# A GNN node update: two of three scaled neighbour sums go to ScalarE, VectorE scales the first and adds over 512 columns

## What was changed

VectorE's three passes over a group's sums, four instructions of 128 columns each, are replaced. VectorE multiplies the first sum by its weight in one instruction over 512 columns, ScalarE multiplies the second and third in eight instructions of 128 columns into a new tile (part), and VectorE adds the two parts to hn in two instructions of 512 columns. The additions are a stage of their own (add_up) behind the norm's scales and the own rows. ScalarE's new stage (weigh) is the first of its step.

```diff
--- before.py
+++ after.py
@@ -1653,6 +1653,8 @@
             wsum = S.sb("wsum", [P, TPG, 3])
             winv = S.sb("winv", [P, TPG, 3])
             wnode = S.sb("wnode", [P, TPG, 3])
+            part = S.sb("part", [P, 2, TPG, 2, D])
+            parted = S.sem("parted")
             hn = S.sb("hn", [P, 2, TPG, D])
             h1t, hnt, ut, h2t = (S.sb(n, [P, 2, ROWS]) for n in ("h1t", "hnt", "ut", "h2t"))
             x2, h2, t2 = (S.sb(n, [P, 2, TPG, D]) for n in ("x2", "h2", "t2"))
@@ -1714,19 +1716,18 @@
                         ready(v, w_inv, g)
                         third = nsc[:, g, S_THIRD, :] if isinstance(g, int) else nsc[:, bass.ds(g, 1), S_THIRD, :]\
                             .rearrange("p o k -> p (o k)")
+                        passed(v, parted, g)
                         v.tensor_tensor(wnode[:, :, :], winv[:, :, :], bc(third, 3), ALU.mult).then_inc(w_there, 1)
                         ready(v, w_there, g)
                         freed(v, n_turned, g)
-                        for k in range(TPG):
-                            ins = v.tensor_scalar(hn[:, u, k, :], sums[:, u, k, 0:D], wnode[:, k, 0:1], None, ALU.mult)
-                        ins.then_inc(hn1, 1)
-                        for j, (before_, after_) in ((1, (hn1, hn2)), (2, (hn2, hn_there))):
-                            ready(v, before_, g)
-                            for k in range(TPG):
-                                ins = v.scalar_tensor_tensor(out=hn[:, u, k, :], in0=sums[:, u, k, j * D:(j + 1) * D],
-                                                             scalar=wnode[:, k, j:j + 1], in1=hn[:, u, k, :],
-                                                             op0=ALU.mult, op1=ALU.add)
-                            ins.then_inc(after_, 1)
+                        v.tensor_tensor(hn[:, u], sums[:, u, :, 0:D], bc(wnode[:, :, 0], D), ALU.mult).then_inc(hn1, 1)
+
+                    def add_up(g, u, r):
+                        ready(v, parted, g)
+                        ready(v, hn1, g)
+                        v.tensor_tensor(hn[:, u], hn[:, u], part[:, u, :, 0, :], ALU.add).then_inc(hn2, 1)
+                        ready(v, hn2, g)
+                        v.tensor_tensor(hn[:, u], hn[:, u], part[:, u, :, 1, :], ALU.add).then_inc(hn_there, 1)
 
                     def update(g, u, r):
                         ready(v, o_prod, g)
@@ -1750,10 +1751,19 @@
                                                          op0=ALU.mult, op1=ALU.add)
                         ins.then_inc(u2_there, 1)
 
-                    pipeline(v, (0, neighbours), (2, scales), (3, own_rows), (1, update))
+                    pipeline(v, (0, neighbours), (2, scales), (3, own_rows), (0, add_up), (1, update))
 
                 @block.scalar
                 def _(act):
+                    def weigh(g, u, r):
+                        ready(act, w_there, g)
+                        freed(act, hn_there, g)
+                        for k in range(TPG):
+                            for j in (1, 2):
+                                ins = act.activation(part[:, u, k, j - 1, :], sums[:, u, k, j * D:(j + 1) * D], ACT.Copy,
+                                                     scale=wnode[:, k, j:j + 1])
+                        ins.then_inc(parted, 1)
+
                     def take_in(g, u, r):
                         ready(act, h_turned, g)
                         freed(act, u_prod, g)
@@ -1793,7 +1803,7 @@
                         ready(act, u2_there, g)
                         act.dma_start(rows_of(u2_tab, g), u2[:, u, :, :]).then_inc(x_out[u], 16)
 
-                    pipeline(act, (2, norm), (0, take_in), (3, store_t), (4, store_u), (2, take_h2), (0, relu_u),
+                    pipeline(act, (0, weigh), (2, norm), (0, take_in), (3, store_t), (4, store_u), (2, take_h2), (0, relu_u),
                              (2, gcn_rows))
 
                 @block.tensor
```

## The computation

```python
avg_a = (a1 / att1[dst] + a2 / att2[dst] + a3 / att3[dst]) / 3.0
m = avg_a * relu(relu(relu(hs @ W_msg_1 + b_msg_1) @ W_msg_2 + b_msg_2) @ W_msg_3 + b_msg_3)
h_neigh = segment_sum(m, dst, num_segments=N) / jnp.maximum(deg, 1.0)
hc = jnp.concatenate([h, h_neigh], axis=1)
out = relu(hc @ W_c1 + b_c1) @ W_c2 + b_c2      # x = x + out, layer norm, ReLU, then the third layer's x @ W.T
```

## Where the time went without the edit

| what | us |
|---|---|
| span of the profiled execution (its own time 7186.24) | 7184.5 |
| node update, first sums gathered to last group | about 4090 to 4985 |
| in it, from 4400 to 4600 (200 us): PE busy, granted clock 0.87 | 147.76 |
| the same 200 us: VectorE busy | 170.33 |
| the same 200 us: ScalarE busy | 112.31 |
| the same 200 us: GpSimd busy | 139.86 |
| from 4200 to 4900, first product into hn (line 1721), 77 groups of four tiles, VectorE busy | 70.7 |
| in the same stretch, line 1711 (wsum, 12 columns), x77, VectorE busy | 61.6 |

### One profiled run, no edit

The page is one execution under the profiler, slowest core; times in us unless marked ns, Lnnn a source line. Parts: engine busy times, 40 slices in busy tenths (PEclk is TensorE's granted clock), DMA queues, the critical chain, the costliest instruction groups (busy, mean ns, idle before and its releaser), DMA issues. The chain is left out here.

```text
span 7184.5 us, 112197 instructions
## 1 busy us (share of the span) xinstructions
PE 5143.1 (72%) x26059; PEld 3871.1 (54%) x26060; DVE 4640.0 (65%) x13261; ACT 2856.3 (40%) x6284; POOL 3874.2 (54%) x3845
## 2 busy tenths in 40 slices
PE   4653888899999998888577677776566367466466
PEld 2442666566666666555455544444465356355455
DVE  5985777566666666333699788886289236146269
ACT  2552656333333333444466555554122123122122
POOL 0003666333333332777566577775774577676776
PEclk8886888899999999899798888888577568578578
DMA  4554666443443433344455566666488369379379
GB/s 162 172 166 72 204 202 203 157 136 129 135 134 129 138 131 109 117 120 124 122 175 174 174 205 200 204 204 187 120 235 228 99 190 288 112 205 285 105 208 262
DMA packets 1206410, 1206.94 MB, mean 168 GB/s; under 512 B 227820, under 2 KB 910596, under 8 KB 1205985
## 3 DMA queue, kind: packets, MB, share of 16 engines
q1 hardware_dynamic: 846624, 493.13, 24.5%
q0 software_dynamic: 144512, 337.01, 17.7%
q10 hardware_dynamic: 215040, 374.17, 13.9%
HBM read 647.14 MB, written 559.12 MB: 168 GB/s over the span
## 5 line engine op out<-in xcount | busy, mean ns | idle before, releaser
L1912 PE MATMUL p_acc<-p_ring,p_hot 128*128 x6272 | 1285.5, 376 | 866.9 <-ACT p_hot L1898 783.5
L1912 PEld LDWEIGHTS p_acc<-p_ring,p_hot 128*128 128x128 f32 x6272 | 1153.0, 263 | 1000.1 <-issue 988.6
L1882 POOL DMA_INDIRECT p_ring<-z_tab,r_src_i x1176 | 1123.8, 956 | 516.4 <-issue 336.4
L1898 ACT CAST p_hot<-m_s 128x512 f32<-128x512 uint8 x784 | 481.5, 618 | 1677.2 <-POOLq L1888 1466.7
L1213 PE MATMUL n_py<-r_w_agg,n_aggt 128*128 128x384 f32 x3136 | 1077.7, 487 | 1.1 <-DVE n_x L1268 1.1
L1213 PEld LDWEIGHTS n_py<-r_w_agg,n_aggt 128*128 128x128 f32 x3136 | 567.4, 191 | 312.7 <-ACT n_aggt L1298 1.3
L1157 POOL TENSOR_TENSOR n_xc<-n_x,r_c_post 128x512 f32<-128x512 f32 x98 | 125.1, 1277 | 896.7 <-DVE n_x L1256 896.6
L425 ACT ACTIVATE n_h<-n_x,n_ln_shift,n_ln_scale 128x128 f32<-128x128 f32 x1176 | 484.1, 482 | 220.5 <-DVE n_ln_shift L418 220.5
L447 POOL DMA_INDIRECT e_rows<-b_tab,r_src_i x392 | 424.5, 1083 | 244.0 <-issue 137.7
L1359 POOL DMA_INDIRECT dn_tab<-m_dlog,r_first_i x392 | 421.6, 1076 | 177.3 <-issue 114.2
L447 POOL DMA_INDIRECT e_rows<-m_tab,r_src_i x392 | 374.6, 956 | 249.9 <-ACT e_scaled L1584 124.7
(11 more groups left out here) (308 smaller groups left out, 11324.0 us busy)
## 6 DMA issues: line engine op xcount, KB each, us to landing
e_tab<-e_res ACTq DMA_DIRECT2D x98, 1024.0 KB
e_tab<-e_res ACTq DMA_DIRECT2D x98, 776.0 KB
z_tab<-p_z SPq DMA_DIRECT2D x294, 256.0 KB
h_tab<-n_h ACTq DMA_DIRECT2D x196, 256.0 KB, 3.6
n_h<-h_tab SPq DMA_DIRECT2D x196, 256.0 KB
y_tab<-p_total SPq DMA_DIRECT2D x196, 256.0 KB
p_y<-y_tab SPq DMA_DIRECT2D x196, 256.0 KB
n_x<-in_x SPq DMA_DIRECT2D x194, 256.0 KB
```

What stands on the lines that cost most here:

```text
L1882: pool.indirect_dma_start(out=self.ring[:, slot * D:(slot + 1) * D], out_offset=None, in_=self.table[:, :], in_offset=bass.IndirectOffsetO ...
L1898: act.copy(self.hot[:, t % TPG, :], s8[:, t, :]).then_inc(self.hot_there, 1)
L1912: ins = pe.matmul(self.acc[:, bass.ds(node * D, D)], self.hot[:, t % TPG, k * P:(k + 1) * P], self.ring[:, bass.ds(at[s] * D, D)], start=F ...
```

## A guess before measuring

The prediction took the order of waits from t2 to the copy and back as the bound: 6.7 plus 5.6 us gives 12.3 us a group instead of 9.1, 98 x 3.2 = 314 us more; 7505 us, range 7390 to 7620.

## On the chip

The kernel now needs 6.1% more time.

The kernel became slower: 7636.58 us, the median of 4 runs (7615.26 to 7643.61), against 7191.16 us before (now 4 runs); the ratio is 1.0611 (95% interval 1.0584 to 1.0637), so 445 us more. Nearly all of it lies in the node update: of the 450 us between the two profiled spans, 434 lie between the first and the last reciprocal of the weights (winv, one a group).

The account below looks back on a forecast made before the run.

Parts of the forecast that it names:

- VectorE's gain of 1.2 us a group: Node update: VectorE loses 2.28 and 0.92 us of work a group and gains three 512-column operations, 2.04 us.
- The way from the end of t2 to the copy of the turned sums: Node update: scalings 2.28, root to handoffs 0.95, own rows 1.14, additions 1.36, transposes 0.65, handoffs 0.3; 6.7 us a group.
- root, scale, shift and handoffs: Between ScalarE's scalings and VectorE's own-row update: estimated at 0.95 us a group.
- Four transposes: TensorE, between the two additions and the copy: 0.65 us a group, with 0.3 us for handoffs estimated beside it.
- The other half of the ring: From the copy of turned sums to the end of t2: 4.93 to 6.33 us, mean 5.6 us a group.
- A lower clock: TensorE's clock, lowered by longer idle times, would add to the forecast time; no size given.
- The forecast's other side: Scalings in ScalarE's idle time without delaying the root: VectorE's 1.2 us leaves the loop, about 7105 us; faster 0.05.

## Afterwards

### Why the forecast had the direction and the mechanism right and the size too small

**The cause.** The change made the kernel 445 us slower (7191 to 7637 us) because it put the new work into a ring through ScalarE, VectorE and TensorE, in which each step waits for the one before and one round takes one group of 512 nodes. ScalarE does its eight scalings (2.44 us) only behind t2, its scaling of the next layer's rows, of the step before, and ahead of the layer norm's square root. VectorE waits for that root before its scales and own rows, and only behind these come the two additions; TensorE waits for the additions before it transposes the sums, and ScalarE copies the transpose. A group of the node update takes 13.51 us instead of 9.04, and 98 x 4.47 = 438 us is nearly all of the loss. The two halves of the ring, as means over the groups that the timelines show from 4200 to 4900 us, with the granted clock from 4300 to 4800:

| kernel | time, us | end of t2 to the copy, us | copy to the end of t2, us | clock |
|---|---|---|---|---|
| before | 7191 | 3.17 | 5.89 | 0.88 |
| changed | 7637 | 6.82 | 6.83 | 0.75 |
| changed, root moved ahead of the scalings | 7414 | 5.01 | 6.26 | 0.81 |
| changed, scalings ahead of the ReLU, additions right behind VectorE's product | 7259 | 2.76 | 6.93 | 0.88 |
| changed, all three products on VectorE, additions left late | 7310 | 4.04 | 6.20 | 0.83 |
| changed, TensorE kept busy in its wait | 7414 | 6.36 | 4.88 | 1.00 |

The third and fourth kernels have the same instructions as the changed one in other places, and take 223 and 377 us less: it is the order and not the amount of work. The fifth has the scalings' work on VectorE, and keeps 119 us of the loss with the additions in their late place.

**VectorE's gain of 1.2 us a group.** It was forecast as real and worthless. The wide operations measured 683 to 692 ns against the forecast's 681. The Trainium skill, in "VectorE: DVE Perf Modes", section on the TRN2 errata, gives (N+151)/0.96 ns for an fp32 tensor_tensor add, which is 691 ns at 512 columns; the trace agrees (692 ns for the second addition, 683 for the first). VectorE's share of the time from 4300 to 4800 us fell from 86 to 49%, and its new time is waiting, 6.2 us a group for the root alone.

**The way from the end of t2 to the copy of the turned sums, forecast at 6.7 us.** It measured 6.74 and 6.91 us in two steps. In the first of them the transposes with their handoffs took 1.16 us where 0.95 had been forecast, and root, scale, shift and handoffs 0.74 us where it had been 0.95: the order of the steps was right, but that the sum came out so close is in part luck. Four transposes had been put at 0.65 us and took 90.3/81 = 1.11 us, for the reason that the next step missed as well.

**The other half of the ring, from the copy to the end of t2, forecast at 5.6 us: this is the step that failed.** It was taken as the mean of two groups of the kernel before (4.93 and 6.33 us), as if the change left it alone. It measured 6.77 us. The first layer's matmuls took (166.0 + 153.1)/80 = 3.99 us a group, where they took (118.5 + 115.7)/77 = 3.04 us before. The missing 1.2 us a group times 98 is 115 us, and the forecast of 7505 us was 131 us too low; its range ended at 7620, below the 7637 measured. A lower clock had been named as something that might add, without a price. A smaller part of the miss was there before the change: the two groups were not typical, as of the 77 groups from 4200 to 4900 us 27 took less than 5 us for this half and 50 took 6.0 to 6.6, with a mean of 5.89 us. The slow one of the two, at 6.33 us, would have given 6.7 + 6.33 = 13.0 us a group and some 7578 us.

**Where that time came from.** TensorE now idles 5.7 us a group for the additions, and its work behind that idle time runs at the lower of its two levels: the first of the first layer's matmuls took 2.08 us there and 1.13 us at the upper one, with a granted clock of 0.75 in the stretch instead of 0.88. With TensorE kept busy in the wait, by matmuls whose result is overwritten, the granted clock was 1.00, the half took 4.95 us in the step read, and the kernel 7414 us: 222 us less than the changed kernel. That is more than what the change had cost in clock, as the kernel before ran at 0.88 itself. Against the kernel before, this half grew by 6.83 - 5.89 = 0.94 us and the transposes by 1.11 - 0.65 = 0.46 us, together 1.4 us of the 4.47, an estimate of some 140 of the 445 us. So the order has a second effect: it makes TensorE wait, and the wait makes TensorE's part of the ring slow. The Trainium skill, in "TensorE: Matmul & The Clock Gate", section "Why this matters for your kernels", warns of idle gaps between bursts of matmuls that send the array back to half its clock; the traces agree, and here the gaps come from another engine's additions. The 222 us and the 223 us of the moved root can't be added: a shorter wait gave back clock as well (0.75 to 0.81). The moved root took 1.81 us a group off the way to the copy and 0.57 us off the other half.

**The way to a gain.** The forecast's other side was that the scalings might run in idle time of ScalarE, for about 7105 us. Placed in the widest wait, ahead of the ReLU, they still delayed that ReLU: in the step read, VectorE's weights came only 3.2 us after the copy began and the scalings ended at 5.6 us, so that the ReLU started 2.9 us after its matmuls had ended. The wait itself was 1.56 us long there, and the scalings take 2.44. The kernel took 7259 us, 0.9% over the kernel before. Idle time of an engine takes work for nothing only where the work's inputs are there when the wait begins and the work fits into it.

**What stays open.** What the order alone costs at an equal clock was not measured, as the kernel before was not run with TensorE filled. With TensorE filled, at a clock of 1.00, the changed kernel is still 223 us over the kernel before at 0.88, so the order costs at least that, as far as the fill itself costs nothing. No order that beats the kernel before was found.

### What to carry to other kernels

Before work is moved from a full engine to an emptier one, write down the ring: for each engine of an in-order pipeline, what stands ahead of the moved work and what behind it waits for another engine. Work placed ahead of a short operation that others need (here 2.44 us ahead of a 0.3 us square root) can delay all of them, whatever the busy shares say. When such a ring grows by idle time of TensorE, price its matmuls at the lower clock, from rows of the same kernel that ran there, and don't take the mean of two groups of the kernel before.

### What the runs showed of the hardware that was not expected

Extra matmuls made a kernel faster: five of 512 columns a group, 4.46 us of TensorE time, took 222 us off 7637 us by keeping the granted clock at 1.00. The clock fell for a part of each group only. In the changed kernel the first of the first layer's matmuls, behind the 5.7 us wait, took 2.08 us, while the eight records of the second layer's matmuls later in the same step took 1.06 to 1.12 us, no more than before the change (1.15 to 1.16 us). The kernel before had both levels too: the same first-layer matmul took 1.13 us in one group and 2.08 us in the next. The size of the effect of the fill, 2.3 us a group, is nearly as large as that of the scalings themselves.
